# A gated cross-mixing layer and its feed-forward: first waves masked in two parts, first stacks on two queues, results scaled late

## The chip, the cores and the metric

One core of a Trainium2 chip runs the whole program. The metric is device microseconds of one execution. "Before" is 222.38 us, the median of three runs (222.08 to 226.91).

## The reference, cut to what matters

```python
# x, ctx: (16, 128, 256); the 128 rows are taken as (H=16, NH=8)
v  = layernorm(x)
kv = v[:, :, :, None, :] * ctx[:, :, None, :, :]        # 8 x 8 pairs per (batch, h)
y  = causal_conv(kv, k[h]) + kv * bias                  # done by FFT of length 512
x  = x + tanh(g0) * sum_i(y[i, j] * ctx[i])             # one row per j
g  = silu((layernorm(x) @ gate_w.T) * gate_s)
u  = (layernorm(x) @ up_w.T) * up_s                     # 256 -> 704
x  = x + tanh(g1) * (((g * u) @ down_w.T) * down_s)     # 704 -> 256
```

The kernel does the convolution as a masked matrix product. For each tile (one h of 16, with 16 batches times 8 members as its 128 rows) it makes products G = v-transposed times c over the 8 members, multiplies them with a Toeplitz matrix T of the filter, and sums the result against c.

## The kernel before, in words

The whole order is written out by hand: each engine has one list of instructions, and semaphores connect the lists. A tile h passes these steps.

- **Loads and splits.** SyncE (SP) loads x and c of the tile (`load_xc`, "xc" below) and c transposed with T (`load_rest`). ScalarE (ACT) rounds c and v to the fast matmul type (`c_high`, `v_high`), GpSimd (POOL) makes the rests (`c_low`, `v_low`). `statistics1` on VectorE (DVE), `inverse_std1` on POOL and `center1`, `normalize1` on ACT make v; for tiles 0 to 2 DVE makes it in one step (`early_normalize1`).
- **Stacks.** SP copies the parts of c and v into `c_stk` and `v_stk`, three DMAs each, high parts first (`stack_c`, `stack_v`), so that one matmul of 32 rows sums their products. They can only start when the parts are there, and everything behind them on SP waits too.
- **Waves.** Each tile has three waves w. TensorE (PE) makes `scores(h, w)` into the four banks of `g_ps`; DVE multiplies banks 0 to 2 with T (`mask_most`, L781, 1536 columns); ACT copies bank 3 out (`take_quarter`, L548) and POOL masks that copy (`mask_quarter`, L388). The next scores wait for both `mask_most` and `take_quarter`, since there is one `g_ps` only.
- **Skip term.** `times_bias` (ACT), `skip_terms` (POOL), `sum_skip` (PE, L1016), `skip_product` (DVE) and `add_skip` (POOL) make the bias term.
- **Mix.** PE sums the masked waves against c in `mix`, then `residual1` (DVE) adds, `statistics2`, `center2`, `normalize2` normalize, `turn_x` (PE) transposes, and `xT_high`, `xT_low` split.
- **Feed-forward.** For each pair of tiles PE makes six units `unit(pair, u)` (gate and up), ACT `silu`, DVE `times_up` (L822), then `down`, and `residual2` (L830) adds x1 and SP stores. The weights are split once by `gate_up_high` (ACT) and `gate_up_low` (DVE, L841), in five portions.

Step k of the lists works on the waves of tile k, the mix of tile k - 1, and units of an older pair; k = 0 to 3 are written out by hand (the start), k = 4 to 19 come from a loop. `scale_down` on POOL multiplies the down matrix, chunk by chunk, with tanh(g1) times down_s.

Of the kernel before, what the change touches and what calls it, by code (L numbers as in the profile page):

```python
# [10 lines left out]
P = 128  # L11
# [23 lines left out]
EARLY = 3  # L35
LAST = H + 3
# [3 lines left out]
SCAL = 2 + 2 * NU  # L40

# [30 lines left out]
def landed(h):  # L72

    return 16 * STACK * (h // DEEP + 1)

# [25 lines left out]
def flamingo(nc, packed, scalars, gate_up_w, down_w, down_s, out):  # L101
# [8 lines left out]
    with ExitStack() as ctx:  # L110
# [3 lines left out]
        def sem(name):  # L114
# [64 lines left out]
        wd_s_ready, wd_scaled, wd_hi_ready, wd_lo_ready = (  # L179
            sem("wd_s_ready"), sem("wd_scaled"), sem("wd_hi_ready"), sem("wd_lo_ready"))  # L180
# [10 lines left out]
            sem("g_done"), sem("most_masked"), sem("quarter_out"), sem("quarter_masked"))  # L191
        mix_done, x1_ready = sem("mix_done"), sem("x1_ready")
# [5 lines left out]
        down_done, res_ready = sem("down_done"), sem("res_ready")  # L198
# [39 lines left out]
        def _(sp):  # L238
# [16 lines left out]
            def stack_c(h):  # L255
# [6 lines left out]
                for part in range(2):  # L262
                    sp.wait_ge(c_lo_ready if part else c_hi_ready, h + 1)
                    for s in range(STACK):
                        if C_PART[s] == part:
                            sp.dma_start(c_stk[s::ROWS, h % DEEP, :, :].bitcast(F32),
                                         c_sp[:, h % DEEP, part, :].bitcast(F32)).then_inc(c_stacked[h % DEEP], 16)

            def stack_v(h):
# [6 lines left out]
                for part in range(2):  # L276
                    sp.wait_ge(v_lo_ready if part else v_hi_ready, h + 1)
                    for s in range(STACK):
                        if V_PART[s] == part:
# [23 lines left out]
            load(4)  # L303
            stack_c(3)
            stack_v(3)
            sp.wait_ge(zero_ready, 1)
# [6 lines left out]
            for k in range(1, LAST + 1):  # L313
                if remainder(k) is not None:
                    store(remainder(k))
                if k > 1:
# [7 lines left out]
        def _(pool):  # L324
# [26 lines left out]
            def c_low(h):  # L351
                if not is_tile(h):
                    return
                pool.wait_ge(c_hi_ready, h + 1)
                nc.gpsimd.tensor_tensor(c_sp[:, h % DEEP, 1, :], c_row(h), c_sp[:, h % DEEP, 0, :].bitcast(F32),
                                        ALU.subtract).then_inc(c_lo_ready, 1)

            def v_low(h):
                if not is_tile(h):
                    return  # L360
                pool.wait_ge(v_hi_ready, h + 1)
                nc.gpsimd.tensor_tensor(v_sp[:, h % DEEP, 1, :], v[:, h % 2, :], v_sp[:, h % DEEP, 0, :].bitcast(F32),  # L362
# [34 lines left out]
            def scale_down(u):  # L397
                if u == 0:
                    pool.wait_ge(wd_s_ready, 1)
                nc.gpsimd.tensor_tensor(wd[:, u, :], wd[:, u, :], wd_s[:, :], ALU.mult).then_inc(wd_scaled, 1)  # L400

            inverse_std1(0)
            c_low(0)
            v_low(0)
            inverse_std1(1)
            c_low(1)
            v_low(1)
            inverse_std1(2)
            c_low(2)

            skip_terms(0)
            mask_quarter(0, 0)
            v_low(2)
            mask_quarter(0, 1)
            skip_terms(1)
# [4 lines left out]
            c_low(3)  # L420
            inverse_std1(3)
            mask_quarter(1, 1)
            skip_terms(2)
            mask_quarter(1, 2)
            v_low(3)
# [3 lines left out]
            c_low(4)  # L429
            inverse_std2(0)  # L430
            mask_quarter(2, 1)
            skip_terms(3)
            add_skip(2)
            mask_quarter(2, 2)
            inverse_std2(1)

            mask_quarter(3, 0)
            inverse_std1(4)
            scale_down(0)
            mask_quarter(3, 1)  # L440
            v_low(4)
            skip_terms(4)
            scale_down(1)
            mask_quarter(3, 2)
            add_skip(3)
            scale_down(2)
            c_low(5)
            scale_down(3)
            inverse_std1(5)
            v_low(5)  # L450
            inverse_std2(2)
            scale_down(4)

            for k in range(EARLY + 1, LAST + 1):
                a, b = first_half(k), second_half(k)
                mask_quarter(k, 0)
                if k == 4:
                    scale_down(5)
# [28 lines left out]
        def _(act):  # L487
            def center1(h):
# [3 lines left out]
                if h >= 2:  # L492
                    act.wait_ge(v_lo_ready, h - 1)
                nc.scalar.activation(v[:, h % 2, :], x_row(h), ACT.Identity, bias=neg_mean[:, h % 2, 0:1]
                                     ).then_inc(centered1, 1)

            def normalize1(h):
                if not is_tile(h):
                    return
                act.wait_ge(centered1, h + 1 - EARLY)  # L500
                act.wait_ge(rstd1_ready, h + 1)
                nc.scalar.activation(v[:, h % 2, :], v[:, h % 2, :], ACT.Copy, scale=rstd[:, h % 2, 0:1]
# [9 lines left out]

            def times_bias(h):
# [641 lines left out]
```

## Time and profile before

| | us |
|---|---|
| median of the three runs | 222.38 |
| lowest, highest | 222.08, 226.91 |
| the profiled execution's own time | 222.93 |
| its span, first to last instruction | 221.0 |
| PE busy | 201.1 (91%) |
| DVE busy | 166.9 (76%) |
| POOL busy | 163.4 (74%) |
| ACT busy | 134.3 (61%) |

Times in the profile count from the start of the span. The difference between own time and span (1.93 us) lies around the first and the last instruction. "Granted clock" is TensorE's: 1.00 is 2.4 GHz, 0.50 is 1.2 GHz.

### The profile page before, as it was taken

How to read it: one execution, taken by the hardware profiler on the slowest of the kernel's cores; microseconds unless marked ns; L12 is line 12 of the kernel's file. 1: busy time of each engine (PE TensorE's matmuls, PEld its weight loads, DVE VectorE, ACT ScalarE, POOL GpSimd, SP SyncE). 2: the span in 40 equal slices, each digit the busy share in tenths (PEclk: the TensorE clock that was granted, in tenths of full speed). 3: DMA queues.
4: the chain of work that ended last, by engine and by line, in shares of the span. 5: the costliest groups of instructions: out<-in, count | busy, mean ns of one | idle time of the engine just before them, and what ended most of it. 6: DMA issues, size and time to landing. Idle time of an engine off the chain costs nothing.

```text
span 221.0 us, 6425 instructions
## 1 busy us (share of the span) xinstructions
PE 201.1 (91%) x2438; PEld 161.9 (73%) x2438; DVE 166.9 (76%) x307; ACT 134.3 (61%) x292; POOL 163.4 (74%) x202
## 2 busy tenths in 40 slices
PE   7556776979999999999999999999999999998994
PEld 7433443676968788696969697878878796978983
DVE  6886898899978878878788777977987778734231
ACT  3567565658665875668664967387648644454350
POOL 7786797997967799769986897789796965633240
PEclk9955899799999999999999999999999999999999
DMA  5879839153526051705262243511240101000101
GB/s 135 290 224 351 263 116 342 38 191 98 165 92 199 28 184 57 260 5 169 71 201 86 81 159 112 180 64 59 84 134 8 66 3 49 3 0 3 47 0 47
DMA packets 22213, 25.77 MB, mean 117 GB/s; under 512 B 2664, under 2 KB 18088, under 8 KB 22056
## 3 DMA queue, kind: packets, MB, share of 16 engines
q1 hardware_dynamic: 21616, 24.85, 34.3%
q10 hardware_dynamic: 568, 0.53, 0.7%
q8 instruction: 19, 0.31, 0.6%
q14 instruction: 10, 0.08, 0.1%
HBM read 10.69 MB, written 2.10 MB: 58 GB/s over the span
## 4 chain that ended last, share of the span: by engine, by line
PE 81%; DVE 13%; issue 1%; ACT 1%; DMA 1%; SPq 1%; POOL 0%; DVEq 0%; POOLq 0%
PE out_ps L989 20%; PE unit_ps L945 15%; PE unit_ps L947 13%; PE unit_ps L946 13%; PE g_ps L966 11%; DVE A L781 7%; PE out_ps L1016 4%; PE turn_ps L1002 3%; PE unit_ps L1057 2%; DVE h L822 1%; DMA v_stk<-v_sp 1%; ACT gate L583 1%; DVE wgu_lo L841 1%; DVE of_head L848 1%; SPq L280 1%
## 5 line engine op out<-in xcount | busy, mean ns | idle before, releaser
L781 DVE TENSOR_TENSOR A<-g_ps,ins 128x1536 f32<-128x1536 f32 x48 | 84.3, 1757 | 16.9 <-PE g_ps L966 16.0
L388 POOL TENSOR_TENSOR A<-Gs,ins 128x512 f32<-128x512 f32 x48 | 62.9, 1310 | 17.0 <-ACT Gs L548 16.8
L945 PE MATMUL unit_ps<-xT_hi,wgu_hi 128*128 128x256 f32 x176 | 52.1, 296 | 2.1 <-DVE wgu_lo L841 1.1
L989 PE MATMUL out_ps<-A,cT_wide 128*32 128x128 f32 (+1 forms) x1024 | 50.4, 339 | 0.0
L946 PE MATMUL unit_ps<-xT_lo,wgu_hi 128*128 128x256 f32 x176 | 49.3, 280 | 0.0
L947 PE MATMUL unit_ps<-xT_hi,wgu_lo 128*128 128x256 f32 x176 | 49.3, 280 | 0.0
L394 POOL TENSOR_TENSOR h_lo<-h,h_hi 128x256 fp32r<-128x256 f32 x42 | 30.9, 739 | 23.0 <-ACT h_hi L604 23.0
L548 ACT ACTIVATE Gs<-g_ps 128x512 f32<-128x512 f32 x48 | 28.5, 593 | 21.1 <-PE g_ps L966 20.0
L989 PEld LDWEIGHTS out_ps<-A,cT_wide 128*32 128x32 f32 x1024 | 28.8, 112 | 15.2 <-issue 4.5
L966 PE MATMUL g_ps<-c_stk,v_stk 32*128 32x128 f32 (+1 forms) x512 | 28.8, 322 | 11.8 <-DVE A L781 9.1
L966 PEld LDWEIGHTS g_ps<-c_stk,v_stk 32*128 32x128 f32 x512 | 19.6, 197 | 24.5 <-DVE A L781 11.4
L822 DVE SCALAR_TENSOR_TENSOR h<-unit_ps,scal,gate 128x256 f32<-128x256 f32 (+1 forms) x48 | 23.2, 482 | 18.6 <-ACT gate L583 18.3
L945 PEld LDWEIGHTS unit_ps<-xT_hi,wgu_hi 128*128 128x128 f32 x176 | 33.1, 188 | 4.1 <-DVE wgu_lo L841 1.3
L583 ACT ACTIVATE gate<-unit_ps,scal 128x256 f32<-128x256 f32 (+1 forms) x48 | 22.6, 472 | 19.3 <-PE unit_ps L947 18.6
L946 PEld LDWEIGHTS unit_ps<-xT_lo,wgu_hi 128*128 128x128 f32 x176 | 33.2, 188 | 0.0
L947 PEld LDWEIGHTS unit_ps<-xT_hi,wgu_lo 128*128 128x128 f32 x176 | 33.1, 188 | 0.0
L945 PE MATMUL unit_ps<-wd_hi,h_hi 128*128 128x256 f32 x84 | 24.5, 292 | 1.1 <-DVE h L822 1.1
L947 PE MATMUL unit_ps<-wd_hi,h_lo 128*128 128x256 f32 x84 | 23.7, 282 | 0.0
L946 PE MATMUL unit_ps<-wd_lo,h_hi 128*128 128x256 f32 x84 | 23.7, 282 | 0.0
L604 ACT ACTIVATE h_hi<-h 128x256 fp32r<-128x256 f32 x42 | 17.4, 413 | 9.8 <-DVE h L822 9.7
L362 POOL TENSOR_TENSOR v_sp<-v,v_sp 128x256 fp32r<-128x256 f32 x16 | 12.2, 765 | 7.7 <-ACT v_sp L511 7.7
L945 PEld LDWEIGHTS unit_ps<-wd_hi,h_hi 128*128 128x128 f32 x84 | 15.9, 189 | 2.4 <-DVE h L822 1.7
(70 smaller groups left out, 295.0 us busy)
## 6 DMA issues: line engine op xcount, KB each, us to landing
ins<-packed SPq DMA_DIRECT2D x29, 256.0 KB, 3.6
c_stk<-c_sp SPq DMA_DIRECT2D x48, 128.0 KB, 2.3
v_stk<-v_sp SPq DMA_DIRECT2D x48, 128.0 KB, 2.1
out<-res SPq DMA_DIRECT2D x16, 128.0 KB, 2.8
wgu<-gate_up SPq DMA_DIRECT2D x1, 1408.0 KB, 7.1
wd<-down SPq DMA_DIRECT2D x1, 640.0 KB, 4.8
ins<-packed ACTq DMA_DIRECT2D x2, 256.0 KB, 5.4
ins<-packed SPq DMA_DIRECT2D x2, 128.0 KB, 2.6
```

Of the source, the lines that this page charges most:

```text
L388: nc.gpsimd.tensor_tensor(by_batch(A[:, a_slot(h, w), RG - 1, :], w), by_batch(Gs[:, w, :], w), T(h, w).unsqueeze(1).broadcast_to([P, n, B ...
L394: nc.gpsimd.tensor_tensor(h_lo[:, u, :], h_all[:, u, :], h_hi[:, u, :].bitcast(F32), ALU.subtract).then_inc(h_lo_ready, 1)
L548: nc.scalar.activation(Gs[:, w, :], g_ps[:, RG - 1, :], ACT.Copy).then_inc(quarter_out, 1)
L583: nc.scalar.activation(gate[lo:P, u % 2, :], unit_ps[0:rows, u % 2, 0:TOK], ACT.Silu, scale=scal[0:rows, GS + u:GS + u + 1]).then_inc(silu ...
L604: nc.scalar.activation(h_hi[:, u, :], h_all[:, u, :], ACT.Copy).then_inc(h_hi_ready, 1)
L781: nc.vector.tensor_tensor(by_batch(A[:, a_slot(h, w), 0:RG - 1, :].rearrange("p r n -> p (r n)"), w), by_batch(g_ps[:, 0:RG - 1, :].rearra ...
L822: nc.vector.scalar_tensor_tensor(out=h_all[lo:P, u, :], in0=unit_ps[lo:P, u % 2, at:at + TOK], scalar=scal[lo:P, US + u:US + u + 1], in1=g ...
L945: nc.tensor.matmul(dest, w_hi, a_hi, start=first, stop=False)
L946: nc.tensor.matmul(dest, w_hi, a_lo, start=False, stop=False)
L947: return nc.tensor.matmul(dest, w_lo, a_hi, start=False, stop=last)
L966: last = nc.tensor.matmul(g_ps[:, rg, n * width:(n + 1) * width], v_stk[rows, h % DEEP, bq, m], c_stk[rows, h % DEEP, bq, l], start=True, ...
L989: last = nc.tensor.matmul(out_ps[rg * QUAD:(rg + 1) * QUAD, mb * P:L], w_at, A[:, a_slot(h, w), rg, n * width:(n + 1) * width], start=((mb ...
```

## The change

1. **Two-part waves, tiles 0 to 2.** `scores` makes banks 0 and 3 first (`outer_done`), then banks 1 and 2 (`g_done`). DVE masks bank 0 (`mask_outer`, 512 columns) and then banks 1 and 2 (`mask_inner`, 1024 columns). The outer banks of the next wave need only `mask_outer` and `take_quarter` of the wave ahead.
2. **First stacks on two queues.** One of the three c DMAs and one of the three v DMAs of tile 0 go out on ACT's queue. `load_rest(1)` moves from ACT's queue to SP, behind the first stacks.
3. **Who splits what.** For tiles 0 to 2 DVE makes the rest of c; tile 0's v is rounded straight from the centred x; ACT centres and normalizes tiles 0 to 2. `gate_up_low(2)` moves from DVE to POOL.
4. **Order.** `sum_skip` goes behind wave 0 in tiles 0 to 3; the order of steps on all engines up to k = 3 is new. The stacks of tile 4 go ahead of the loads of the down matrix and of `load(5)` on SP; `c_high(5)` goes ahead of `silu(0, 0)`, and `center1(5)` ahead of `silu(0, 2)` on ACT.
5. **Results scaled.** `scale_down` is gone. The down matrix stays as loaded, and DVE multiplies each result (`scale_result`) before it adds x1.

The core of the diff:

```diff
-                        if C_PART[s] == part:
+                        if C_PART[s] == part and (h, s) != (0, STACK - 1):
...
             stack_c(0)
             stack_v(0)
+            load_rest(1)
+            load_xc(3)
             stack_c(1)
             stack_v(1)
-            load_xc(3)
             sp.dma_start(wgu[:, :, :], gate_up_w).then_inc(wgu_loaded, 16)
+            load_xc(4)
             stack_c(2)
             stack_v(2)
             load_rest(2)
             load_rest(3)
-            load(4)
             stack_c(3)
             stack_v(3)
+            load_rest(4)
+            stack_c(4)
+            stack_v(4)
             sp.wait_ge(zero_ready, 1)
             sp.dma_start(wd[:, 0:FULL, :], down_w[0:FULL * P, :].rearrange("(c p) n -> p c n", p=P)
...
+            def mask_outer(h, w):
+
+                dve.wait_ge(outer_done, waves(h, w))
...
+                nc.vector.tensor_tensor(by_batch(A[:, a_slot(h, w), 0, :], w), by_batch(g_ps[:, 0, :], w),
+                                        T(h, w).unsqueeze(1).broadcast_to([P, n, BANK // n]), ALU.mult
+                                        ).then_inc(outer_masked, 1)
+
+            def mask_inner(h, w):
+
+                dve.wait_ge(g_done, waves(h, w))
...
+                                        ).then_inc(most_masked, 1)
...
+            def scale_result(pair, s):
                 dve.wait_ge(down_done, pair + s + 1)
...
+                nc.vector.tensor_tensor(res[:, s, :], unit_ps[:, s, 0:L], wd_s[:, :], ALU.mult).then_inc(res_scaled, 1)
+
+            def residual2(pair, s):
+                dve.wait_ge(res_scaled, pair + s + 1)
+                nc.vector.tensor_tensor(res[:, s, :], res[:, s, :], x1[:, (pair + s) % XSLOTS, :], ALU.add
                                         ).then_inc(res_ready, 1)
...
                 if waves(h, w) > 1:
+                    pe.wait_ge(quarter_out, waves(h, w) - 1)
+                if is_fine(h):
+                    if waves(h, w) > 1:
+                        pe.wait_ge(outer_masked, waves(h, w) - 1)
+                    blocks(h, w, (0, RG - 1)).then_inc(outer_done, 1)
+                if waves(h, w) > 1:
                     pe.wait_ge(most_masked, waves(h, w) - 1)
-                    pe.wait_ge(quarter_out, waves(h, w) - 1)
+                blocks(h, w, (1, 2) if is_fine(h) else range(RG)).then_inc(g_done, 1)
```

On SP, from the first stack that waits for a freed buffer to the loads of tile 5. `c_stk` and `v_stk` rows are the stacks, `wd` and `wd_s` the down matrix and its scales, `ins` the tile loads (128x1x512 is x and c). Before:

```order
L280 DMA v_stk<-v_sp 32x4x256 [waits v_lo_ready]
L307 DMA wd<-down 128x5x256 [waits zero_ready]
L309 DMA wd<-down 64x256
L310 DMA wd_s<-down_s 128x256
L248 DMA ins<-packed 128x1x512
L252 DMA ins<-packed 128x512
L248 DMA ins<-packed 128x1x512 [waits x1_ready]
L252 DMA ins<-packed 128x512
L266 DMA c_stk<-c_sp 32x4x256 [waits c_hi_ready,g_done]
```

The same place of SP after, from the last stack of tile 3 on:

```order
L288 DMA v_stk<-v_sp 32x4x256 [waits v_lo_ready]
L260 DMA ins<-packed 128x512
L274 DMA c_stk<-c_sp 32x4x256 [waits c_hi_ready,g_done]
L274 DMA c_stk<-c_sp 32x4x256
L274 DMA c_stk<-c_sp 32x4x256 [waits c_lo_ready]
L288 DMA v_stk<-v_sp 32x4x256 [waits v_hi_ready,g_done]
L288 DMA v_stk<-v_sp 32x4x256
L288 DMA v_stk<-v_sp 32x4x256 [waits v_lo_ready]
L319 DMA wd<-down 128x5x256 [waits zero_ready]
L321 DMA wd<-down 64x256
L322 DMA wd_s<-down_s 128x256
L256 DMA ins<-packed 128x1x512
```

The load of tile 5's x and c now stands behind the last stack of tile 4, which waits for `v_low(4)` on POOL; before it stood behind the stacks of tile 3.

On ACT, step k = 3 after the change. `Gs` is `take_quarter`, `c_sp` is `c_high(5)`, `gate` is `silu`, the first `v` row with `neg_mean` is `center1(5)`:

```order
L567 ACTIVATE Gs<-g_ps 128x512 [waits quarter_masked,g_done]
L547 ACTIVATE c_sp<-ins 128x256 [waits c_stacked2,xc_loaded5]
L602 ACTIVATE gate<-unit_ps,scal 128x256 [waits unit_done]
L567 ACTIVATE Gs<-g_ps 128x512 [waits quarter_masked,g_done]
L602 ACTIVATE gate<-unit_ps,scal 128x256 [waits unit_done]
L609 ACTIVATE wgu_hi<-wgu 128x2x384
L707 ACTIVATE wd_s<-wd_s,tanh_g 128x256 [waits tanh_ready,wd_loaded]
L504 ACTIVATE v<-ins,neg_mean 128x256 [waits vb_ready,v_lo_ready,moments1_ready]
L602 ACTIVATE gate<-unit_ps,scal 128x256 [waits h_ready,unit_done]
```

And the same place before, from the second `silu` on:

```order
L590 ACTIVATE wgu_hi<-wgu 128x2x384
L583 ACTIVATE gate<-unit_ps,scal 128x256 [waits unit_done]
L583 ACTIVATE gate<-unit_ps,scal 128x256 [waits h_ready,unit_done]
L494 ACTIVATE v<-ins,neg_mean 128x256 [waits v_lo_ready,moments1_ready]
L502 ACTIVATE v<-v,rstd 128x256 [waits rstd1_ready,centered1]
```

The first and the third `silu` of pair 0 have each got one more instruction ahead of them: `c_high(5)` with its wait for the load, and `center1(5)` with its wait for `statistics1(5)`.

## Rows read from the trace of the kernel before

**Rows 1.** The page, part 1 (engines) and part 2 (40 slices of 5.5 us).

```profile
PE 201.1 (91%) x2438; PEld 161.9 (73%) x2438; DVE 166.9 (76%) x307; ACT 134.3 (61%) x292; POOL 163.4 (74%) x202
...
PE   7556776979999999999999999999999999998994
...
PEclk9955899799999999999999999999999999999999
```

**Rows 2.** What TensorE waited for, whole run: total us, times, longest.

```profile
PE g_ps L966 <- DVE A L781: 9.1, 6, 2.1
PE g_ps L966 <- DMA v_stk<-v_sp: 2.7, 1, 2.7
```

**Rows 3.** Stretches: busy us (count), and for TensorE alone its granted clock.

```profile
111.00:128.00 17.00, 17.00 (x236) 13.05 (x236) 14.26 (x24) 11.77 (x28) 13.54 (x18) 1.00 0.42 137
...
10.00:11.00 1.00, 0.09 (x4) 0.67 0.68 231
...
24.00:25.00 1.00, 1.00 (x36) 1.00 0.97 347
...
40.00:41.00 1.00, 1.00 (x10) 0.50 0.00 0
```

**Rows 4.** The chain that ended last, start to first mask: start, us, what.

```profile
7.51 0.60 SPq L280
...
8.16 2.62 DMA v_stk<-v_sp
...
11.76 1.77 DVE A L781
```

**Rows 5.** DVE's groups by form: busy us, mean ns, idle before.

```profile
L781 DVE TENSOR_TENSOR A<-g_ps,ins 128x1536 f32<-128x1536 f32 x48 | 84.3, 1757 | 16.9 <-PE g_ps L966 16.0
...
L815 DVE TENSOR_TENSOR xT_lo<-turn_ps,xT_hi 128x256 fp32r<-128x256 f32 x16 | 6.7, 416 | 1.2 <-ACT xT_hi L573 1.2
```

**Rows 6.** Timeline in tiles 0 and 3: start, us, engine, operation, idle before.

```profile
20.16 2.79 PE L989 MATMUL out_ps<-A,cT_wide 128*32 128x256 f32 x24
...
37.25 1.76 DVE L781 TENSOR_TENSOR A<-g_ps,ins 128x1536 f32<-128x1536 f32 x1 [0.29 <-PE g_ps L966]
38.09 0.58 ACT L548 ACTIVATE Gs<-g_ps 128x512 f32<-128x512 f32 x1
38.75 1.27 POOL L388 TENSOR_TENSOR A<-Gs,ins 128x512 f32<-128x512 f32 x1 [1.16 <-ACT Gs L548]
42.73 0.74 POOL L362 TENSOR_TENSOR v_sp<-v,v_sp 128x256 fp32r<-128x256 f32 x1
```

**Rows 7.** SP's queue: the load of tile 5; and landing of the x and c loads.

```profile
32.98 0.55 SPq L248 DMA_DIRECT2D ins<-packed  x1
...
DMA to landing us min/median/max: 3.0/5.1/5.7
```

**Rows 8.** Timeline of DVE at k = 3 and 4, and TensorE's second scores at k = 4.

```profile
45.23 0.68 DVE L841 TENSOR_TENSOR wgu_lo<-wgu,wgu_hi 128x512 fp32r<-128x512 f32 x1
...
47.89 1.11 DVE L841 TENSOR_TENSOR wgu_lo<-wgu,wgu_hi 128x512 fp32r<-128x512 f32 x1
48.93 0.41 DVE L745 BATCH_NORM_STATS2 stats<-ins 128x6 f32<-128x256 f32 x1
...
49.80 0.42 DVE L759 BATCH_NORM_STATS2 stats<-x 128x6 f32<-128x256 f32 x1
...
50.67 0.47 DVE L822 SCALAR_TENSOR_TENSOR h<-unit_ps,scal,gate 128x256 f32<-128x256 f32 x1
...
53.16 0.51 PE L966 MATMUL g_ps<-c_stk,v_stk 32*128 32x256 f32 x8
```

**Rows 9.** Timeline of DVE in a later pair, and at the end.

```profile
112.73 0.75 DVE L830 TENSOR_TENSOR res<-unit_ps,x 128x256 f32<-128x256 f32 x2
114.21 1.76 DVE L781 TENSOR_TENSOR A<-g_ps,ins 128x1536 f32<-128x1536 f32 x1 [0.73 <-PE g_ps L966]
...
217.34 0.78 DVE L830 TENSOR_TENSOR res<-unit_ps,x 128x256 f32<-128x256 f32 x2 [2.87 <-PE unit_ps L947]
```

More of the change, by code:

```diff
@@ L35 @@
 EARLY = 3
+FINE = 3
 LAST = H + 3
@@ L642, in _ @@
             v_high(3)
+            take_quarter(1, 1)
+            nc.scalar.activation(gate[:, 0, 0:2], scal[:, GX:GF + 1], ACT.Silu)
             take_quarter(1, 2)
@@ L649, in _ @@
             spread_cT(2)
-            gate_up_high(2)
+            center1(4)
+            normalize1(4)
+            v_high(4)
             center2(0)
@@ L967, in scores, with mix @@
                                                 c_stk[rows, h % DEEP, bq, l], start=True, stop=True)
-                last.then_inc(g_done, 1)
-            def mix(h, part):
+                return last
+            def mix(h, first, last):
                 if not is_tile(h):
                     return
-                if part == 0:
+                if first == 0:
                     pe.wait_ge(cT_ready, h + 1)
@@ L983, in mix @@
                         pe.wait_ge(x1_ready, h)
-                blocks = [(0, 2), (0, 3), (0, 0)] if part == 0 else [(0, 1)] + [(1, bq) for bq in range(BQ)]
-                for mb, bq in blocks:
+                for mb, bq in MIX[first:last]:
                     w, n, width = (bq // 2, bq % 2, L) if mb == 0 else (2, bq, P)
@@ L1071, in _ @@
                              ).then_inc(bias_spread, 1)
-            for k in range(LAST + 1):
+            scores(0, 0)
+            sum_skip(0)
+            scores(0, 1)
+            scores(0, 2)
+            scores(1, 0)
+            sum_skip(1)
+            mix(0, 0, 2)
+            scores(1, 1)
+            mix(0, 2, 8)
+            scores(1, 2)
+            scores(2, 0)
+            sum_skip(2)
+            mix(1, 0, 3)
+            scores(2, 1)
+            mix(1, 3, 8)
+            scores(2, 2)
+            turn_x(0)
+            scores(3, 0)
+            sum_skip(3)
+            mix(2, 0, 3)
+            turn_x(1)
+            scores(3, 1)
+            mix(2, 3, 8)
+            unit(0, 0)
+            scores(3, 2)
+            unit(0, 1)
+            unit(0, 2)
+            unit(0, 3)
+            for k in range(EARLY + 1, LAST + 1):
                 a, b, r = first_half(k), second_half(k), remainder(k)
@@ L1103, in _ @@
                 elif a is not None:
-                    if k > 3:
-                        unit(a, 0)
-                    for u in range(1, 4):
+                    for u in range(4):
                         unit(a, u)
```

250 lines of the change are left out of this document (144 added, 106 removed).

## Prediction

> **What bounds the kernel now.** I read the page's engine shares and slices first [rows 1]: TensorE is busy 91% of the span, and the slices below 9 all lie in the first tenths and at the end. Between 111 and 128 us it is busy the whole 17.00 us [rows 3], and its list of waits for the whole run has 9.1 us on VectorE's masks, 2.7 us on the first stacks and 1.1 us on a weight split, each of them before 50 us, and little else [rows 2]. So there are two regimes. Up to about 50 us masks, stacks and the TensorE clock set the pace; from there on TensorE is the bound and VectorE has room. Whatever the change does up to 50 us is carried to the end unchanged, so I follow one marker: the start of TensorE's second scores of tile 4, 53.16 us before [rows 8]. Behind it only the tail is left to cost.
>
> The granted clock matters in the start. It falls in the stretch 10 to 11 us (0.67 there), after TensorE has stood waiting for the first stacks (2.7 us [rows 2]), and is 1.00 again from 24 to 25; it is low once more at 40 to 41 [rows 3], and the slices show both valleys [rows 1]. At the low level (1.2 GHz) the first part of tile 0's mix took 2.79 us [rows 6].
>
> **The change, part by part.**
>
> *First stacks.* Before, the last v DMA was issued at 8.16, behind another of 0.60 us, and landed 2.62 us later; the first mask began at 11.76 [rows 4]. With one c and one v DMA taken off SP's queue, the last one goes out about 1.3 us earlier, so the scores could begin near 9.5. But VectorE gets work there: three rests of c and one of v at about 0.42 each (the nearest row is a 256-column subtraction, 416 ns [rows 5]), the statistics of three tiles, and a memset that stood there before. By my count of its list it is free at 11.0. Gain at the first mask 0.8 us, not 1.3.
>
> The Trainium skill, page "DMA: Bandwidth & Descriptors", section "Issuing engines are not separate DMA queues", says that starting DMAs on several engines saves only the issue time, usually small beside the transfer; by it the second queue would be worth almost nothing. Here an issue is 0.60 us against 2.62 to landing, so the saved issues count, though it is VectorE that eats them. Either way the sum keeps 0.8.
>
> *Two-part waves.* A mask of 1536 columns takes 1757 ns and 256 columns take 416 [rows 5], so a line through both gives 685 ns for 512 and 1221 for 1024 columns: 0.15 us more work for each of the nine waves, 1.3 us in all. What goes is the wait for scores between masks (TensorE's waits for a mask, 9.1 us [rows 2], are the other face of the same turn-taking). So VectorE's list becomes the bound from tile 0 to tile 2. Its work from 11.0 to the last mask of tile 2 is nine waves at 1.91 (17.2), three skip products and two residuals at 0.48, the like of a `times_up` (2.4), two first and two second statistics at 0.87, as from 48.93 to 49.80 (3.5), one weight split between 0.68 and 1.11 (0.8) [rows 8]: 23.9, so 34.9 without any wait. The statistics of tile 4 and the xT rest of tile 0 are now inside this stretch, and the weight split 0 is later in it.
>
> *Waits that remain there.* In tile 0 the skip sum stands between wave 0 and wave 1 and fits under the inner mask at either clock. ACT's `take_quarter(0, 1)` stands behind `normalize1(2)`, which waits for POOL's `inverse_std1(2)`, which stands behind `mask_quarter(0, 0)`; I get 15.4 for its end, so the outer scores of wave 2 are ready at 16.1 while VectorE is free at 15.4: 0.7 us. In tile 1 two blocks of the mix stand ahead of `scores(1, 1)`, 1.8 us at the low clock or 0.9 at the high: 0.45 us if the clock is back at about 21. The residual of tile 0 then waits 0.3 for the mix. With semaphore gaps (some 0.3) the last inner mask of tile 2 ends near 36.7, and the first mask of tile 3 starts at 37.3, against 37.25 [rows 6]. The two-part waves and the stacks have paid only for the work that was drawn forward. That is the first result: the marker of tile 3 does not move.
>
> *From there to tile 4.* VectorE has less left (one weight split went to POOL, the statistics of tile 4 are done). But look at SP's order. `load_xc(5)`, issued at 32.98 before [rows 7], stands now behind the last v stack of tile 4, which waits for `v_low(4)`, which on POOL stands behind `mask_quarter(3, 0)`, which waits for ACT's copy. From 37.3: copy ends at 38.15, the POOL mask (1.27) at 39.45, `v_low` (0.74) at 40.2 [rows 6], the v issue and the three of the down matrix at 0.6 each, so the load is issued at 42.6. These loads land 3.0 to 5.7 us after issue [rows 7]; nothing else is on the queues then but the down matrix just ahead of it, so I take 3.4: 46.0. `c_high(5)` waits for it on ACT and `silu(0, 0)` is behind it. `unit(0, 0)` itself would be done near 44.8. So silu ends at 46.9, `times_up` 47.4, `mask(3, 2)` behind it 49.15, `times_up(0, 1)` 49.6. Then both statistics (1.75), then `center1(5)` on ACT, and only behind that `silu(0, 2)` and `times_up(0, 2)` (0.5 each), at 52.8; the first mask of tile 4 behind it ends at 54.6. Before, `times_up(0, 2)` ran at 50.67 and the second scores at 53.16 [rows 8]. So the marker is 1.45 us later. The bounds of the landing put it between 1.0 and 3.7 later.
>
> *Scaling.* Six `scale_down` leave POOL: worth nothing, for POOL is not what TensorE waits for; they would count if `v_low` stood behind them. Sixteen products of 0.42 come to VectorE, two per pair, between two masks. In that place VectorE idled 0.73 us before the second mask, behind the two adds [rows 9], and the additions fill 0.75: hidden, by a hair, for seven pairs. For the last pair nothing hides them. There the two adds, 0.78 us from 217.34, stand right behind the last product, and the first store needs only the first of them [rows 9]. Now both products come first, and the first add ends two instructions later, the second three quarters of a microsecond later: 0.7 us more.
>
> **The sum.** The profiled execution took 222.93, its span 221.0. 222.93 + 1.45 + 0.7 = 225.1. It lay 0.55 above the median of the runs, so I forecast 224.6 for the median. About 2% (4.4 us) is what a measurement of this kernel can tell from no change, and this is half of that.
>
> **Rivals.**
>
> *A: the head gains and the load does not hold* (the faster side). If the waits of tiles 0 to 2 close up, the first mask of tile 3 starts at 35.3, 2.0 earlier. If in addition the load of tile 5 is there when `unit(0, 0)` ends (the point from which this decides), the silu chain follows TensorE: by my count of its list 5.9 us from the first mask, at the high clock, then silu, mask, statistics and silu again, and the marker is at 49.7, 3.5 us early. With the tail that gives 222.4 - 3.5 + 0.7 = 219.6. Only the first of the two gives 222.4 - 2.0 + 1.45 + 0.7 = 222.5, only the second 223.3. For it: SP's DMAs are quiet at 40 us (0 GB/s in that stretch [rows 3]). Against it: the distance from scores to landing is a chain of fixed times, about 8.7 us.
>
> *B: the clock returns late.* If it stays at 0.50 up to 24.0 as before [rows 3], the mix of tile 0, 2.79 us for its first twelve products alone [rows 6], goes at the low level throughout, the residual waits for it, and the first mask of tile 3 is near 38.7. Everything behind moves by 1.4: 226.0. For it: TensorE's new gaps while it waits for the take-out copies. Against it: from 18 us on its list has no gap in my count.
>
> *C: the products do not hide* (slower by over 2%). The new add reads SBUF twice, beside a busy POOL. The weight split of 512 columns, which does so too, took 0.68 us at 45.23 and 1.11 at 47.89 [rows 8]; if each of the two adds is stretched by 0.4, the second mask is 0.8 late in seven pairs, TensorE's slack there is about 0.2, and 4 us come on top: 228.6. It decides once the four operations take over 1.7 us together. For this the Trainium skill, page "SBUF — State Buffer", has the shared port pair of VectorE and GpSimd as an exclusive lock whose loser blocks fully, for VectorE operations with two SBUF inputs. By it an add would wait for up to one POOL mask.
>
> **How the numbers follow.** My forecast's case (the load holds, marker 1.0 to 2.2 late) has 0.42. A in its three forms has 0.28, B 0.17, C 0.07, and 0.06 is left for something else. The likeliest gives 224.6. The range takes in most of A's and all of B's: 220.6 to 227.0. Below 217.9 lies only an A better than my best count, 0.04; above 226.8 lie C, the far end of the landing and some of B: 0.10; within 2%: 0.86.
>
> **What would show it.** In the changed profile: first mask at 11.0; masks of 0.69 and 1.22; the first full mask of tile 3 at 37.3; ACT idle before `c_high(5)` until about 46.0, put down to a DMA; the second scores of tile 4 at 54.6; a wait of TensorE for the mask there; four VectorE operations of 1.5 us per pair with no new wait of TensorE; and 0.7 us more from the last product to the end. I am wrong first if `c_high(5)` finds its load there, and second if the first mask of tile 3 comes before 36.

## Result and the profile after

The changed kernel takes 235.49 us (median of four runs, 234.79 to 238.24), the kernel before, run beside it, 223.75 (four runs). The ratio is 1.057, 95% interval 1.051 to 1.063: slower, and outside the predicted range. The profiled execution took 234.79 with a span of 232.9, so the span grew by 11.9 us. Executions of one kernel differ in TensorE's mean granted clock (0.970 down to 0.937 over all runs below) and the lower clock goes with the longer time, so where two kernels are close I name executions of like clock.

First the same page parts as in [rows 1] (engines, slices, clock; a slice is 5.8 us now):

```profile
PE 204.3 (88%) x2438; PEld 163.1 (70%) x2438; DVE 175.9 (76%) x332; ACT 136.5 (59%) x298; POOL 158.8 (68%) x193
...
PE   7549676967999999899997999799979999997992
...
PEclk9965996799999999999999999999999999999998
```

The starting stretch still shows its two valleys of the clock, but there is something new: from slice 17 to slice 30, TensorE has an 8 and three 7s where before there were only 9s. The clock does not fall there, so these are true waits. Here is what TensorE waited for, over the whole run:

```profile
PE g_ps L1050 <- DVE A L838: 5.1, 5, 1.2
PE g_ps L1050 <- DVE A L826: 4.7, 4, 3.4
PE unit_ps L1021 <- DVE h L879: 3.3, 5, 1.8
PE g_ps L1050 <- ACT Gs L567: 3.1, 3, 1.6
PE g_ps L1050 <- DVE A L818: 2.4, 2, 1.6
PE g_ps L1050 <- DMA v_stk<-v_sp: 1.6, 1, 1.6
```

L838 is the full mask of tiles 3 and up, L818 and L826 are the outer and inner parts in tiles 0 to 2. Of the 9.1 us of [rows 2], 7.1 are left in the start (4.7 and 2.4), and waits for ACT's copies (`Gs`, 3.1) have come up beside them. From 60 us to the end the list has the first row unchanged: all five of its waits are there. The kernel before has no such row in that stretch.

**The steady part.** VectorE in the pair of [rows 9]:

```profile
117.21 1.76 DVE L838 TENSOR_TENSOR A<-g_ps,ins 128x1536 f32<-128x1536 f32 x1 [0.37 <-PE g_ps L1050]
118.88 0.74 DVE L889 TENSOR_TENSOR res<-unit_ps,wd_s 128x256 f32<-128x256 f32 x2
119.54 2.25 DVE L893 TENSOR_TENSOR res<-res,x 128x256 f32<-128x256 f32 x2
121.71 1.74 DVE L838 TENSOR_TENSOR A<-g_ps,ins 128x1536 f32<-128x1536 f32 x1
```

GpSimd beside it:

```profile
119.34 1.28 POOL L405 TENSOR_TENSOR A<-Gs,ins 128x512 f32<-128x512 f32 x1 [0.86 <-ACT Gs L567]
120.58 0.92 POOL L369 TENSOR_TENSOR c_sp<-ins,c_sp 128x256 fp32r<-128x256 f32 x1
121.47 1.45 POOL L405 TENSOR_TENSOR A<-Gs,ins 128x512 f32<-128x512 f32 x1
```

The products (one input from PSUM) cost what was forecast, 0.74 for two. The two sums, which now read both inputs from SBUF, take 2.25 in place of 0.75. The idle 0.73 of [rows 9] is gone and the mask starts with no wait of its own; TensorE waits for it instead. All operations on `res` (duration min/median/max in ns, first and last start):

```profile
L889 DVE TENSOR_TENSOR res<-unit_ps,wd_s x16: 413/414/425, 69.5 to 228.3; 128x256 f32<-128x256 f32 x16
L893 DVE TENSOR_TENSOR res<-res,x x16: 414/952/1383, 70.1 to 229.0; 128x256 f32<-128x256 f32 x16
```

The same view of the kernel before has 416 ns for all sixteen sums, the first at 64.9 and the last at 217.7. From the first sum to the last is thus 152.8 us before and 158.9 after. I use this distance below as the measure of the steady part.

**The start.** SP's queue and then ACT's timeline around the load of tile 5, and TensorE's second scores of tile 4 (the marker, 53.16 in [rows 8]):

```profile
43.62 0.59 SPq L256 DMA_DIRECT2D ins<-packed  x1
44.25 0.59 SPq L260 DMA_DIRECT2D ins<-packed  x1
```

```profile
49.07 0.42 ACT L547 ACTIVATE c_sp<-ins 128x256 fp32r<-128x256 f32 x1 [5.22 <-DMA ins<-packed]
49.39 0.46 ACT L602 ACTIVATE gate<-unit_ps,scal 128x256 f32<-128x256 f32 x1
```

```profile
57.76 0.51 PE L1050 MATMUL g_ps<-c_stk,v_stk 32*128 32x256 f32 x8 [1.05 <-ACT Gs L567]
```

Ahead of them, VectorE in tile 0, and then from the first full mask of tile 3 on:

```profile
10.83 0.62 DVE L818 TENSOR_TENSOR A<-g_ps,ins 128x512 f32<-128x512 f32 x1
11.37 1.20 DVE L826 TENSOR_TENSOR A<-g_ps,ins 128x1024 f32<-128x1024 f32 x1
...
16.01 0.69 DVE L818 TENSOR_TENSOR A<-g_ps,ins 128x512 f32<-128x512 f32 x1 [1.13 <-PE g_ps L1050]
...
38.02 1.76 DVE L838 TENSOR_TENSOR A<-g_ps,ins 128x1536 f32<-128x1536 f32 x1 [0.67 <-PE g_ps L1050]
39.70 0.82 DVE L906 TENSOR_TENSOR wgu_lo<-wgu,wgu_hi 128x512 fp32r<-128x512 f32 x1
42.92 0.42 DVE L872 TENSOR_TENSOR xT_lo<-turn_ps,xT_hi 128x256 fp32r<-128x256 f32 x1 [2.40 <-ACT xT_hi L592]
```

The load was issued at 43.62, one microsecond later than I had counted, and `c_high(5)` could run only at 49.07. VectorE stood 3.43 us before `times_up(0, 0)`. The marker is 4.6 us late. TensorE's wait there (1.05 us) is for ACT's copy and not, as forecast, for the mask: the mask at 55.51 was over at 57.25.

**The tail.** From the start of the last pair to the end of the span it is 5.0 us (227.93 to 232.9) against 3.7 before:

```profile
227.93 0.78 DVE L889 TENSOR_TENSOR res<-unit_ps,wd_s 128x256 f32<-128x256 f32 x2 [2.87 <-PE unit_ps L1023]
228.63 0.75 DVE L893 TENSOR_TENSOR res<-res,x 128x256 f32<-128x256 f32 x2
```

Here GpSimd is at rest, and the same sum instruction takes 0.75 for two. So 11.9 us is 4.6 up to the marker, 6.0 from there to the start of the last pair and 1.3 at the end.

### The profile page after: what moved, and what is told of

The parts are those of the page before. It is cut to its first block, busy times and chain, and to the rows that moved or that the text cites. A ratio compares the mean times of both kernels' runs of the same rounds, so it can differ in the third digit from the quotient of the medians.

```text
span 232.9 us, 6457 instructions
## 1 busy us (share of the span) xinstructions
PE 204.3 (88%) x2438; PEld 163.1 (70%) x2438; DVE 175.9 (76%) x332; ACT 136.5 (59%) x298; POOL 158.8 (68%) x193
## 4 chain that ended last, share of the span: by engine, by line
PE 72%; POOL 7%; DVE 5%; issue 4%; ACT 4%; DMA 3%; SPq 1%; ACTq 0%; DVEq 0%; POOLq 0%
PE out_ps L1072 17%; PE unit_ps L1021 14%; PE unit_ps L1023 12%; PE unit_ps L1022 12%; PE g_ps L1050 9%; POOL A L405 4%; PE out_ps L1099 3%; DMA ins<-packed 3%; PE unit_ps L1141 2%; PE turn_ps L1085 2%; DVE A L838 2%; ACT Gs L567 1%; ACT gate L602 1%; POOL rstd L353 1%; DVE h L879 1%
## 5 line engine op out<-in xcount | busy, mean ns | idle before, releaser
L405 POOL TENSOR_TENSOR A<-Gs,ins 128x512 f32<-128x512 f32 x48 | 63.9, 1331 | 26.6 <-ACT Gs L567 26.1
L838 DVE TENSOR_TENSOR A<-g_ps,ins 128x1536 f32<-128x1536 f32 x39 | 68.4, 1754 | 9.6 <-PE g_ps L1050 8.7
L1050 PE MATMUL g_ps<-c_stk,v_stk 32*128 32x128 f32 (+1 forms) x512 | 30.5, 320 | 16.9 <-DVE A L838 5.1
L1050 PEld LDWEIGHTS g_ps<-c_stk,v_stk 32*128 32x128 f32 x512 | 20.8, 196 | 29.3 <-issue 20.7
L602 ACT ACTIVATE gate<-unit_ps,scal 128x256 f32<-128x256 f32 (+1 forms) x48 | 22.5, 469 | 17.2 <-PE unit_ps L1023 16.5
L1022 PEld LDWEIGHTS unit_ps<-wd_lo,h_hi 128*128 128x128 f32 x84 | 15.8, 188 | 0.0
```

The costliest lines, as they stand in the source:

```text
L405: nc.gpsimd.tensor_tensor(by_batch(A[:, a_slot(h, w), RG - 1, :], w), by_batch(Gs[:, w, :], w), T(h, w).unsqueeze(1).broadcast_to([P, n, B ...
L602: nc.scalar.activation(gate[lo:P, u % 2, :], unit_ps[0:rows, u % 2, 0:TOK], ACT.Silu, scale=scal[0:rows, GS + u:GS + u + 1]).then_inc(silu ...
L838: nc.vector.tensor_tensor(by_batch(A[:, a_slot(h, w), 0:RG - 1, :].rearrange("p r n -> p (r n)"), w), by_batch(g_ps[:, 0:RG - 1, :].rearra ...
L1022: nc.tensor.matmul(dest, w_hi, a_lo, start=False, stop=False)
L1050: last = nc.tensor.matmul(g_ps[:, rg, n * width:(n + 1) * width], v_stk[rows, h % DEEP, bq, m], c_stk[rows, h % DEEP, bq, l], start=True, ...
```

## The experiments

The edits are against the changed kernel unless another is named. Each ran beside the kernel before on the same chip; "ratio" is against that.

**The scaling edit alone, on the kernel before.** `scale_down` out, `scale_result` in, nothing else.

```diff
-            scale_down(0)
...
-                nc.vector.tensor_tensor(res[:, s, :], unit_ps[:, s, 0:L], x1[:, (pair + s) % XSLOTS, :], ALU.add
+                nc.vector.tensor_tensor(res[:, s, :], unit_ps[:, s, 0:L], wd_s[:, :], ALU.mult).then_inc(res_scaled, 1)
...
+                nc.vector.tensor_tensor(res[:, s, :], res[:, s, :], x1[:, (pair + s) % XSLOTS, :], ALU.add
```

> The kernel before with the scaling edit alone: scale_down gone from GpSimd, scale_result on VectorE, and the add then reads SBUF twice. Theory (the add waits for GpSimd's masks): the two adds of a pair take about 2.2 us instead of 0.75 in the pairs 2 to 10, six later pairs lose about 1.0 us each, the tail 1.3 us, so 223 to 224 plus 7 gives 229 to 231. Rival (the head alone is guilty, the later lag is carried from there by another chain): adds of 0.4 us each, 0.7 to 1.3 us in the tail, 224 to 225.

Measured: 229.99 us (229.13 to 230.87), ratio 1.029 (1.023 to 1.035). The operations on `res`, same view as above:

```profile
L825 DVE TENSOR_TENSOR res<-res,x x16: 413/955/1396, 65.2 to 223.8; 128x256 f32<-128x256 f32 x16
```

The durations are the same as in the full change, and first to last is 158.6. So the scaling edit makes the whole loss of the steady part by itself, without any of the new start.

**The product kept in PSUM.** The sum then reads one input from PSUM.

```diff
-                nc.vector.tensor_tensor(res[:, s, :], unit_ps[:, s, 0:L], wd_s[:, :], ALU.mult).then_inc(res_scaled, 1)
+                nc.vector.tensor_tensor(unit_ps[:, s, 0:L], unit_ps[:, s, 0:L], wd_s[:, :], ALU.mult).then_inc(res_scaled, 1)
...
-                nc.vector.tensor_tensor(res[:, s, :], res[:, s, :], x1[:, (pair + s) % XSLOTS, :], ALU.add
+                nc.vector.tensor_tensor(res[:, s, :], unit_ps[:, s, 0:L], x1[:, (pair + s) % XSLOTS, :], ALU.add
...
-                    pe.wait_ge(res_scaled, pair - 1 + u)
+                    pe.wait_ge(res_ready, pair - 1 + u)
```

> The changed kernel, but scale_result writes its product back into PSUM and the add reads PSUM and x1, so no VectorE operation of the two reads SBUF twice; the next unit waits for the add. Theory (lock with GpSimd): four operations of 0.37 to 0.42 us each, the lag of the later pairs (6.0 us) gone, tail 0.8 instead of 1.3: 235.5 - 6.5 = 229. Rival (four operations between two masks are too many in themselves): the lag stays at half or more, 232 to 235.

Measured: 230.5 us (229.01 to 232.13), ratio 1.029 (1.021 to 1.037). The same place on VectorE's timeline:

```profile
120.76 0.75 DVE L889 TENSOR_TENSOR unit_ps<-unit_ps,wd_s 128x256 f32<-128x256 f32 x2
121.42 0.75 DVE L893 TENSOR_TENSOR res<-unit_ps,x 128x256 f32<-128x256 f32 x2
```

The sums are back at 0.75, first to last is 153.3, and TensorE's waits for the full mask are gone behind 60 us. The median came down by 5.0, and at like clock by 5.8 (229.01 at 0.962 against 234.79 at 0.960).

**The same form, on the kernel before:** the scaling edit alone, with the product in PSUM.

> The kernel before with the scaling edit alone, but the product is written to PSUM, so that each of the two products and two sums of a pair reads one input from PSUM. Theory L (the price of scaling the results is the sums' reading both inputs from SBUF beside GpSimd, 1.5 us a pair): four operations of 0.37 to 0.42 us each, of which 0.73 us lies in an idle stretch, so 222.5 to 224.5, against 229.99 of e1_scale_only. Rival O (any work of VectorE put ahead of that mask costs its length): 0.75 us in each of eight pairs, 228 to 229.

Measured: 224.34 us (223.66 to 226.31), ratio 1.009 (1.005 to 1.013). VectorE's timeline in the pair of [rows 9]:

```profile
112.53 0.75 DVE L821 TENSOR_TENSOR unit_ps<-unit_ps,wd_s 128x256 f32<-128x256 f32 x2
113.19 0.75 DVE L825 TENSOR_TENSOR res<-unit_ps,x 128x256 f32<-128x256 f32 x2
114.00 1.76 DVE L770 TENSOR_TENSOR A<-g_ps,ins 128x1536 f32<-128x1536 f32 x1
```

The four operations fill the idle stretch to within 0.1 us, as the prediction had it for all of them: from mask to mask it is 3.15 us here (110.85 to 114.00) and before the change (111.06 to 114.21). Not all of it is hidden: first to last is 153.7, as TensorE's waits for the xT rest and for `times_up` behind 60 us grew from 2.0 to 2.7, and from the last pair to the end it is 4.5 us against 3.7. Of the 2.9% of the scaling edit, 2.0 points are the place of the product, and 0.9 is left for these two.

**GpSimd's masks cut short**, to tell whether two SBUF inputs are slow by themselves or only beside GpSimd. From tile 4 on, this kernel leaves out all but 2 of the 512 columns of GpSimd's part of each mask, so its output is another one.

```diff
+                if h > EARLY:
+                    nc.gpsimd.tensor_tensor(A[:, a_slot(h, w), RG - 1, 0:2], Gs[:, w, 0:2], Gs[:, w, 2:4], ALU.mult
+                                            ).then_inc(quarter_masked, 1)
+                    return
```

> The changed kernel, with the GpSimd part of each mask from tile 4 on cut to 2 of its 512 columns (the mask of the fourth block is left out there, so the output is another one). Theory L (the two sums of the remainder take 2.26 us in place of 0.75 because GpSimd reads and writes SBUF beside them): with nothing long on GpSimd at that place the two sums take 0.75 to 1.0 us, the mask behind them starts 1.1 to 1.5 us earlier and the time falls by 5 to 7 us, to 229 to 231. Rival S (two inputs from SBUF are slow by themselves): the two sums stay at 2.2 us or more.

Measured: 230.01 us (229.19 to 231.48), ratio 1.033 (1.027 to 1.039). Operations on `res`:

```profile
L897 DVE TENSOR_TENSOR res<-res,x x16: 409/418/869, 71.5 to 225.5; 128x256 f32<-128x256 f32 x16
```

And around the pair, GpSimd and VectorE:

```profile
118.95 0.20 POOL L406 TENSOR_TENSOR A<-Gs 128x2 f32<-128x2 f32 x1 [0.85 <-ACT Gs L571]
119.25 0.73 POOL L369 TENSOR_TENSOR c_sp<-ins,c_sp 128x256 fp32r<-128x256 f32 x1
```

```profile
119.46 1.14 DVE L897 TENSOR_TENSOR res<-res,x 128x256 f32<-128x256 f32 x2
```

The same instructions have a median of 418 ns here, and the pair is longer than 0.75 only where a `c_low` of 0.73 us still runs. First to last is 154.0. So it is GpSimd's work beside them that stretches the sums.

**The load of tile 5 ahead of the stacks of tile 4 on SP.**

```diff
             load_rest(4)
+            load(5)
             stack_c(4)
...
-            load(5)
```

> The changed kernel with the loads of tile 5 ahead of the stacks of tile 4 on SP. Theory (silu of pair 0 is held by the load of tile 5, landed at 49.1 us): c_high(5) finds its load, silu follows the first unit at about 46.3, the second scores of tile 4 start near 54.7 instead of 57.8: 3 us off, 232.5. Rival (the order centre-before-silu and the late first mask of tile 3 cost it anyway): 1 us off or less.

Measured: 233.68 us (230.44 to 235.06), ratio 1.036 (1.026 to 1.046). The profiled execution was the lowest, 230.44 at a clock of 0.963, which is 4.35 below that of the changed kernel (0.960). In it VectorE no longer waits before `times_up(0, 0)` (45.92), but it does, as in the changed kernel, before the product of unit 2:

```profile
51.30 0.48 DVE L879 SCALAR_TENSOR_TENSOR h<-unit_ps,scal,gate 128x256 f32<-128x256 f32 x1 [0.94 <-ACT gate L602]
```

```profile
53.96 0.51 PE L1050 MATMUL g_ps<-c_stk,v_stk 32*128 32x256 f32 x8 [1.03 <-ACT Gs L567]
```

The marker came from 57.76 to 53.96: the load's place cost 3.8 of the 4.6 us, and 0.8 is left. The steady part stayed at 158.9.

**Both edits.**

> Both edits: product kept in PSUM, and loads of tile 5 early. If the two causes are independent, the sum of both: 6.5 + 3 off 235.5, about 226. If VectorE's lag hid part of the other, less.

Measured: 226.45 us (225.85 to 228.76), ratio 1.015 (1.008 to 1.022); spans 232.9 to 224.7. The two edits take back 8.2 of the 11.9 us of span; the interval ends just above 2%. In this profiled run the marker was at 55.64, because tile 2 ran late: the clock was 0.50 once more between 30 and 32 us, VectorE waited 1.12 us for scores at 31.56 (0.17 with the load's edit alone), and the first full mask of tile 3 started at 39.43.

**Then `center1(5)` behind `silu(0, 2)` on ACT.**

> The run with both edits (226.5 us), and in it centre of tile 5 put back behind the third silu of pair 0. Theory (the third silu waits for the statistics through it): VectorE's idle of 0.94 us before the third product of pair 0 goes, the second scores of tile 4 come 0.9 us earlier, 225.5. Rival (the mask there waits for ScalarE's copy or the late fourth mask anyway): no change.

Measured: 225.67 us (224.8 to 226.27), ratio 1.013 (1.006 to 1.020). The wait of 0.94 us before the product of unit 2 is gone, but VectorE now waits 0.78 us before that of unit 3 (54.45), and TensorE still 1.03 us for ACT's copy at the marker. The median is 0.8 lower with overlapping runs: small, if anything.

**The new start without the scaling edit:** `scale_down` back on GpSimd at its old places, with the load and `center1(5)` as in the last two.

> The new head without the scaling edit: the down matrix is scaled on GpSimd as before, its loads and the loads of tile 5 stand on SP ahead of the stacks of tile 4 as before, centre of tile 5 behind the third silu. What is left of the change is the two-part waves, the two queues, who splits what, and the order up to step 3. Theory (no gain in the head, as its first full mask of tile 3 is at 38 us against 37.25): 0.5 to 2 us above the kernel before, 223.5 to 225. Rival (the head gains and only the end spoiled it): 219 to 222.

Measured: 227.19 us (224.75 to 229.53), ratio 1.023 (1.013 to 1.033); the span of the lowest run was 222.9. I had expected 223.5 to 225. At like clock it is 1.2 to 2.5 us above the kernel before (224.75 at 0.962 against 222.26 to 223.54 at 0.961). Two things were late in its trace: the first full mask of tile 3 (38.18, as in the changed kernel), and `times_up(0, 3)`, the fourth product of the pair:

```profile
54.70 0.48 DVE L891 SCALAR_TENSOR_TENSOR h<-unit_ps,scal,gate 128x256 f32<-128x256 f32 x1 [2.16 <-ACT gate L615]
```

**The same with whole waves in tiles 0 to 2** (`FINE = 0`).

> The same head alone, with the waves of tiles 0 to 2 made and masked in one part. If the two parts are worth the waits they take out (0.4 to 0.8 us a wave less 0.15 of more work, and VectorE the bound): 2 to 4 us slower than the head alone. If they gave only places where the order waits elsewhere: within 1 us of it.

Measured: 227.93 us (226.99 to 228.13), ratio 1.022 (1.015 to 1.029). Its first full mask of tile 3 is at 38.47, and TensorE waited 10.9 us for masks, against 6.5 for both parts. The two-part waves bring 0.3 us at that mark. The profiled run is 3.3 us longer than that of both parts, but its clock was also low for longer (0.50 up to 43 us, where the other was back at 1.00 from 41 to 42), and the times of the runs overlap: no gain of the two parts can be told.

**The weight split 0 behind the first full mask of tile 3** (on the kernel without scaling edit).

```diff
-            gate_up_low(0)
             mask_outer(2, 2)
...
             mask_most(3, 0)
+            gate_up_low(0)
```

> The head alone, with weight split 0 of VectorE moved from ahead of the last wave of tile 2 to behind the first mask of tile 3. TensorE stood 3.4 to 4.0 us there and its clock fell. Theory (that split and the GpSimd lock make the stand-still): the first full mask of tile 3 comes 1.1 to 1.4 us earlier, the clock may stay, 1 to 2.5 us faster than the head alone. Rival (VectorE is the bound, the work is only moved): no change.

Measured: 225.97 us (223.75 to 227.45, ten runs), ratio 1.010 (1.005 to 1.015). In its trace the clock stays at 1.00 at tile 3, but it was at 0.50 from 29 to 32 us instead, so this one trace does not show that the edit removes a valley. The mask of tile 4 starts at 49.90, 0.9 earlier than without the edit; but then:

```profile
52.47 0.51 ACT L527 ACTIVATE v<-v,rstd 128x256 f32<-128x256 f32 x1 [2.58 <-POOL rstd L354]
```

```profile
49.76 0.72 POOL L418 TENSOR_TENSOR wd<-wd,wd_s 128x256 f32<-128x256 f32 x1
50.45 0.73 POOL L370 TENSOR_TENSOR c_sp<-ins,c_sp 128x256 fp32r<-128x256 f32 x1
51.14 0.73 POOL L418 TENSOR_TENSOR wd<-wd,wd_s 128x256 f32<-128x256 f32 x1
51.83 0.54 POOL L354 TENSOR_TENSOR rstd<-var_eps,minus_half 128x1 f32<-128x1 f32 x1
```

GpSimd did two scalings and the low part of c before the standard deviation of tile 5; ACT's `normalize1(5)` waited for that, the fourth sigmoid of the pair (unit 3, which the next expectation calls unit 2) stood behind it, and VectorE waited 2.15 us before its product.

**That order put right.** `inverse_std1(5)` first, `inverse_std2(2)` late, and the statistics in the order of the kernel before.

```diff
-            inverse_std2(2)
             add_skip(3)
+            inverse_std1(5)
             scale_down(2)
             c_low(5)
+            v_low(5)
             scale_down(3)
-            inverse_std1(5)
-            v_low(5)
+            inverse_std2(2)
...
-            statistics2(2)
             statistics1(5)
+            statistics2(2)
```

> The kernel of e8_split0_later with one more change of order: GpSimd takes the standard deviation of tile 5 ahead of the third and fourth scaling of the down matrix and of the low part of the context of tile 5, and VectorE the statistics of tile 5 ahead of the second ones of tile 2, both as in the kernel before. Theory H (what was left of the 3 us of e8_split0_later is the sigmoid of unit 2 standing on ScalarE behind the normalizing of tile 5, which waited 2.58 us for GpSimd): that wait falls under 0.5 us, the product of unit 2 of pair 0 no longer waits 2.15 us on VectorE, and the time falls from 226.0 to 223 to 224.5. Rival H2 (the lead is lost later, in the wait for the copies of ScalarE or in the start of the steady part): the wait goes but the time stays within 0.5 us of 226.0.

Measured: 221.49 us (221.36 to 225.04, ten runs), before 222.8 (25 runs), ratio 0.995 (0.991 to 0.998). The interval lies below 1, so it is faster than both kernels, but by half a per cent only, well inside 2%. VectorE (the products of units 2 and 3 around the mask) and ACT at the place in question, the sums, and the clock:

```profile
49.28 0.47 DVE L891 SCALAR_TENSOR_TENSOR h<-unit_ps,scal,gate 128x256 f32<-128x256 f32 x1
49.92 1.76 DVE L850 TENSOR_TENSOR A<-g_ps,ins 128x1536 f32<-128x1536 f32 x1 [0.17 <-PE g_ps L1054]
51.59 0.47 DVE L891 SCALAR_TENSOR_TENSOR h<-unit_ps,scal,gate 128x256 f32<-128x256 f32 x1
```

```profile
49.21 0.51 ACT L527 ACTIVATE v<-v,rstd 128x256 f32<-128x256 f32 x1 [0.18 <-POOL rstd L354]
```

```profile
L899 DVE TENSOR_TENSOR res<-unit_ps,x x16: 414/415/425, 63.6 to 216.4; 128x256 f32<-128x256 f32 x16
```

```profile
PEclk9955969999999999999999999999999999999999
```

The wait of 2.15 us is gone, and the first sum comes 1.3 us earlier than before the change; from there on the distance is 152.8, as before it. The second scores of tile 4 start at 51.85 against 53.16. The clock still has two valleys: the second one, at tile 3 in the kernel before (slice 8), lies from 29 to 32 us here (slice 6), as in the previous run. At like clock the new order is worth 2.3 to 2.8 us (221.36 to 221.50 at 0.969, against 223.75 to 224.20 at 0.967 to 0.969); the larger distance of the medians comes from the clock of the other runs.

**ACT's copies ahead of the normalizing** in tiles 0 and 2, on that kernel.

```diff
             times_bias(1)
+            take_quarter(0, 1)
             center1(2)
             normalize1(2)
             v_high(2)
-            take_quarter(0, 1)
...
             center1(4)
+            center2(0)
+            take_quarter(2, 1)
             normalize1(4)
             v_high(4)
-            center2(0)
-            take_quarter(2, 1)
```

> The kernel of e9_pool_order, and on ScalarE the copy of the scores of tile 0, second wave, stands ahead of the normalizing of tile 2, and that of tile 2, second wave, ahead of the normalizing of tile 4. Theory C (TensorE's waits for these copies, about 1.4 us in the first tile, are on the path): another 0.5 to 1.5 us less than e9_pool_order. Rival D (the stacks of tiles 2 and 4 then come late, and scores wait for them by as much): the same or up to 1 us slower.

Measured: 222.24 us (220.75 to 223.3), ratio 0.995 (0.991 to 1.000). TensorE's wait for the copies fell from 1.4 to 0.7 us. The medians show no gain. Two of its ten runs had a clock of 0.969, and these took 220.75 and 220.78, some 0.6 us less than the previous kernel at that clock; the others had 0.951 to 0.960 and took 221.2 to 223.3. With two runs that is a hint only.

## Why the prediction was wrong, step by step

- **Regimes.** "From there on TensorE is the bound and VectorE has room" was right for the kernel before and wrong after: the edit itself used up the room in five of eight places. With the product in PSUM, where the instructions are as many but none is longer, the room was enough but for 0.5 to 0.9 us.
- **Scaling hidden "by a hair".** This is the step that failed most: 6.0 of the 11.9 us. I costed sixteen products, which took their 0.37 each. I did not cost the sums again, whose first input moved from PSUM to SBUF; I kept them at [rows 9] and left the stretch to rival C at a chance of 0.07. In the middle of the run the four operations take 2.9 us (118.88 to 121.79) and not 1.5; TensorE's waits of up to 1.2 follow in five pairs, 5.1 of the 6.0 us. The first pair shows less (1.55 us for its two sums), the last three 0.75 to 0.98, where GpSimd has less to do.
- **Rival C** named the mechanism, and its point of decision (four operations over 1.7 us) was passed. Its price, 0.4 us each, was too low: in the pair shown they took 0.75 us more each. The row it rested on, a weight split at 0.68 and at 1.11 in one kernel [rows 8], was the evidence that it deserved more: an instruction that reads SBUF twice had been seen to take either time.
  In the pair shown above, the first sum started 0.2 us after GpSimd's mask, took 1.37 us and ended at 120.91, after the mask (to 120.62) was over; `c_low` took 0.92 in place of 0.73 (to 121.50); the second sum (0.96 us) ended at 121.79, after `c_low`; the next mask of GpSimd took 1.45 in place of 1.28. They take turns whole. The Trainium skill, page "SBUF — State Buffer", section "SBUF: two separate sides", states this as an exclusive lock for the whole instruction against VectorE operations with two SBUF inputs, and the trace agrees. I cited the rule, and then priced the rival by a mean stretch. A turn taken whole would have meant a sum that waits for most of a 1.3 us mask.
- **The load of tile 5.** The place and the direction were right, the size off: 4.6 us in place of 1.45 at the marker, and 3.8 of them go when the load alone is moved. Two terms were mis-sized, by 3.1 us together, and the chain behind them was right to 0.1 (8.7 us from `c_high(5)` to the marker, 8.6 said). The load was issued at 43.6 and not 42.6: the start of tile 3 was 0.7 late, and `v_low(4)` took 1.18 and not 0.74, with a weight split on VectorE beside it (39.70, 0.82 us), of which a shorter copy on ACT gave back half. And it landed 5.4 us after issue, near the upper end of [rows 7], not 3.4. The row to take was at hand: in the kernel before, this very load, issued at 32.98, landed after 5.7 us, the longest of [rows 7]. I had argued that nothing else was on the queues; but five more loads were issued right behind it, up to 47.5, and the DMA engines were busy throughout from 44 to 50 us (a share of 0.96 to 1.15). That the landing was long because of them was not tested.
- **First stacks and masks.** First mask at 10.83 (11.0 said), masks of 0.68 and 1.21 in the middle (0.69 and 1.22 said), first full mask of tile 3 at 38.02 (37.3 said). The first scores start at 9.42 and VectorE is the late one, as said. But that 37.3 came so near is partly luck, for two errors cancel. From the first mask to the end of tile 2 (10.83 to 37.03) VectorE waited 3.7 us, where I had 1.45, and its own work took 22.5 and not 23.9: a two-part wave moves the list on by 1.74 us (16.01 to 17.75) and not by 1.91, as successive records overlap. The times of the run without the two parts do not tell it from the one that has them.
- **Rival B** had the clock nearly right, and its 38.7 for the first mask of tile 3 was no further off than my 37.3. I had the clock back at about 21 us; it came back in the stretch 23 to 24, and the largest of VectorE's waits (0.45 said) was for scores behind the mix of tile 0 at the low clock:

```profile
20.00:21.00 1.00, 1.00 (x12) 0.50 0.68 234
23.00:24.00 1.00, 1.00 (x32) 0.94 0.73 242
```

```profile
22.47 0.69 DVE L818 TENSOR_TENSOR A<-g_ps,ins 128x512 f32<-128x512 f32 x1 [1.65 <-PE g_ps L1050]
```

The clock was low once more from 37 to 43 us, which my count behind tile 2 did not carry. The scores ahead of the first full mask of tile 3 took 0.80 us at 37.17, where the like take 0.51 at the high clock: 0.3 of the 0.7 us there, and the longer list to the end of tile 2 is another 0.3. Behind it the first part of tile 2's mix took 2.79 us at 39.06, and VectorE stood 2.40 us before the xT rest at 42.92.

- **Tail.** 0.7 said, 1.3 measured. The two products account for 0.7. The other 0.6 is the last store, whose issue on SP took 1.26 us in this one execution and 0.60 before. With the scaling edit alone it took no longer than before, and there the end came 0.6 us later than before, so this term was right.
- **Removing `scale_down` "worth nothing".** That holds for the kernel before, but not for every order: with them back in the new start, moving `inverse_std1(5)` ahead of two of them (with the statistics' order) was worth 2.3 to 2.8 us at like clock. They are free only where nothing that ACT needs stands behind them.

What stays open: which executions get which valleys of the clock. The profiled one of the kernel before had a valley at 37 to 41 us; the same start with the scaling edit alone had none there. With the new start the profiled executions with the product in PSUM, with both edits, with the masks cut short, and the three with the later weight split had an extra valley between 26 and 34 us, and the others had none there, though the first three edits act only behind it. The first full mask of tile 3 at 38.28 with the load's edit alone and at 39.43 with both goes with that. The runs of the kernel before alone reach from 222.0 us at a clock of 0.969 to 225.0 at 0.953.

## What to carry to other kernels

When an edit splits one operation in two, cost both halves by their operands' places, not by their element counts: an operation that used to read PSUM and now reads SBUF twice is another operation once GpSimd is busy. If a result must be scaled and then added to on VectorE, leave the intermediate in PSUM. When a load is moved behind another step on a queue, ask when it is issued, how long that same load took to land so far, and whether the first thing that waits for it stands ahead of something urgent on its engine. Before a small gain is believed, compare executions with the same valleys of the clock.

## What the runs showed of the hardware that I had not expected

- A 128x256 f32 sum with both inputs in SBUF took 0.41 us alone (the runs with GpSimd idle or cut short) and up to 1.40 beside GpSimd; with one input in PSUM it took 0.42 in all sixteen cases, whatever GpSimd did.
- GpSimd loses as well: its 512-column mask took 1.28 us, 1.45 or 2.00 (the last in the kernel before at 53.83, beside a weight split of 768 columns), and its 256-column subtraction 0.73, 0.92 or 1.18. The one that waits ends at a fixed distance behind the other: a sum 0.28 to 0.29 us after GpSimd's instruction (in the first pair and in the one shown, twice each), a 256-column subtraction 0.59 after VectorE's (both pairs, and `v_low(4)`).
- The length of TensorE's last wait alone does not tell what the clock does. A wait of 3.36 us before the scores at 37.17 was followed by a clock of 0.50 in the stretch 37 to 38, and one of 2.38 us (37.03, in the run that was faster than both kernels) by 1.00; but in the kernel before a wait of 1.92 us (36.41) was followed by 0.83 from 37 to 38 and by 0.50 behind it.
